# Four graph layers on one core: the first graph's neighbours with six slots by products and seven gathered, its weight folds and last sums in another order

### What is the reference?

```python
# layer 0, as in the reference: h is [8, 1024, 128], adj is [8, 1024, 1024]
h = relu(layernorm(x))
scores = where(adj != 0, -arange(N), -inf)
vals, idx = top_k(scores, 25)                    # the first 25 neighbours in order
feats = where(vals > -inf, h[idx], -inf)
agg = feats.max(axis=2)
agg = where(degree <= 25, maximum(agg, 0), agg)
x = x + relu(concat([h, agg]) @ W0 + b0)
# layer 1: x = x + softmax(mask(leaky(src_i + dst_j))) @ Wh
# layer 2: x = x + relu(softmax(mask(leaky(q k^T / sqrt(128)))) @ hW)
# layer 3: as layer 1, with 8 heads
```

### Which lines change?

- `EARLY` goes from 8 to 7: in the first graph seven slots of each tile are gathered, and `DENSE` = 13 - 7 = 6 passes of `dense` fetch the rest.
- x is loaded ahead of the adjacency; its moments, deviation and shift come ahead of the search, and its normalisation ahead of six of the eight mask rows.
- In the counting, tiles 4 to 7 take one product with the sum of the masks of tiles 0 to 3 (made on VectorE) in place of four products.
- The folds of the weights of later layers leave the stretch ahead of and within the counting, on TensorE and VectorE, and stand behind the first passes of `dense`; `list_chosen` and `turn_chosen` move one pass later.
- In the join, the last tile's sum and one part of the next graph's search stand within the first half; `keep_warm` runs 0 and 4 matmuls ahead of the two turns in place of 8 and 40.

```diff
-EARLY = 8
+EARLY = 7
...
+        mask_sum = picked[:, T - 1, :]
...
-        FIRST_BANKS, NEXT_BANKS = (ps_n[:, :], ps_m[:, :]), (ps_e[:, 2, :], ps_e[:, 3, :])
+        FIRST_BANKS, NEXT_BANKS = (ps_a[:, 0, :], ps_a[:, 1, :]), (ps_e[:, 2, :], ps_e[:, 3, :])
...
-            load_adj(0, 0)
             load_x(0)
-            for q in (1, 2, 3):
+            for q in range(4):
                 load_adj(0, q)
...
             act.wait_ge(consts, 14)
-            for t in range(HALF):
+            for f in range(2):
+                next_deviation(0, f)
+            for t in range(0, 2):
                 far_row(0, 0, t)
             for f in range(2):
-                next_deviation(0, f)
-            for f in range(2):
                 next_norm(0, f, True)
-            for t in range(HALF, T):
+            for t in range(2, T):
                 far_row(0, 0, t)
...
                     pe.matmul(o, before_b[:, :], mask_t[:, j, c], start=True, stop=False)
-                    for i in range(j):
+                    if j >= HALF:
+                        pe.wait_ge(mask_sum_ready, 3)
+                        pe.matmul(o, ones_b[:, :], mask_sum[:, c], start=False, stop=False)
+                    for i in range(HALF if j >= HALF else 0, j):
                         pe.matmul(o, ones_b[:, :], mask_t[:, i, c], start=False, stop=False)
...
             for s in range(DENSE):
                 dense(s)
                 if s == 0:
+                    pe.wait_ge(setup_v, 10)
+                    for i in range(2):
+                        pe.matmul(ps_m[:, i * C:i * C + C], qk_w[:, i, :], ww_turned, start=True, stop=True)
...
+                if s == 1:
+                    pe.wait_ge(setup_v, 11)
+                    pe.matmul(folded[:, 0:C], mq, mk, start=True, stop=True)
...
                     list_chosen(0)
-                if s == 1:
+                if s == 2:
                     turn_chosen(0)
+            pe.wait_ge(setup_v, 17)
             pe.wait_ge(chosen_t_ready, 1)
             pe.wait_ge(dense_max_ready, DENSE)
             for f in range(2):
-                keep_warm(8 if f == 0 else 40, ps_e[:, 3, :])
+                keep_warm(0 if f == 0 else 4, ps_e[:, 3, :])
                 next_turn(0, f)
...
+            for f in range(2):
+                next_moments(0, f, nxt0)
+            for f in range(2):
+                next_shift(0, f)
             parts0 = iter(SEARCH_PARTS)
             for part in range(HALF + 3):
                 search(0, 0, nxt0, *next(parts0))
...
             for part in range(HALF + 3):
                 search(0, 0, nxt0, *next(parts0))
                 if part == 1:
+                    for j in range(1, HALF):
+                        dve.wait_ge(mask_t_ready, j + 1)
...
+                        dve.tensor_tensor(mask_sum, mask_t[:, 0, :] if j == 1 else mask_sum, mask_t[:, j, :], ALU.add)\
+                            .then_inc(mask_sum_ready, 1)
+                if part == 2:
                     dve.wait_ge(h0_part_ready, 1)
...
                 next_over(0, f)
+                if f == 0:
+                    search_next(1)
+                    reduce(0, nxt0, T - 1)
                 next_finish(0, f)
                 first_moments(0, f, nxt0)
                 layer_shift(0, 0, f)

             pick(0, range(T))
+            attention_weights()
             reduce(0, nxt0, 0)
-            choose(0, 0, nxt0)
...
                 if s == 1:
-                    list_over(0, 0)
+                    score_weights()
+                    choose(0, 0, nxt0)
...
-                search_next((0, 1, 2, 2, 2)[s])
+                if s == 2:
+                    list_over(0, 0)
+                    folded_weights()
+                search_next((0, 0, 2, 2, 1, 1)[s])
+            reduce_over(0, nxt0)
+            reduce(0, nxt0, T - 2)
             keep_most(DENSE - 1)
-            reduce(0, nxt0, DENSE)
-            reduce_over(0, nxt0)
             begin(0)
-            for t in range(T - 2, T):
-                reduce(0, nxt0, t)
             begin(1)
```

More of the change, by code:

```diff
@@ L300, in graph_layers_kernel @@
         stored = sem("stored")
+        mask_sum_ready = sem("mask_sum_ready")
         place_counted = sem("place_counted")
@@ L1138, in _ @@
             pe.wait_ge(consts, 14)
-            pe.wait_ge(weights_in, N_WEIGHTS)
-            pe.matmul(ps_e[:, 3, 0:2], w1_sb[:, :], a1_sb[:, :], start=True, stop=True).then_inc(setup_pe, 1)
-            pe.transpose(ps_e[:, 2, 0:C], ww_sb[:, :], ident[:, :]).then_inc(setup_pe, 1)
             next_turn_features(0, FIRST_BANKS)
@@ L1146, in _ @@
             turn_mask(0, 0, 1)
+            pe.wait_ge(weights_in, N_WEIGHTS)
+            pe.matmul(ps_m[:, 400:402], w1_sb[:, :], a1_sb[:, :], start=True, stop=True)
+            pe.transpose(ps_m[:, 2 * C + 2:3 * C + 2], ww_sb[:, :], ident[:, :]).then_inc(setup_pe, 1)
+            pe.wait_ge(h0_t_ready, 2)
             count_places(0)
             turn_mask(0, 0, 2)
[L1150 to L1164, removed]
             for j in range(1, T):
@@ L1168, in _ @@
                     turn_mask(0, 0, j + 2)
-            pe.wait_ge(setup_v, 17)
             rank(0)
@@ L1176, in _ @@
                 if s == 0:
+                    pe.wait_ge(setup_v, 10)
+                    for i in range(2):
+                        pe.matmul(ps_m[:, i * C:i * C + C], qk_w[:, i, :], ww_turned, start=True, stop=True)
+                        last = pe.matmul(ps_m[:, 2 * C + i:2 * C + i + 1], qk_w[:, i, :], cols[:, 0:1],
+                                         start=True, stop=True)
+                    last.then_inc(setup_pe, 1)
+                if s == 1:
+                    pe.wait_ge(setup_v, 11)
+                    mq, mk, cq, ck = qk_turned[:, 0, :], qk_turned[:, 1, :], cols[:, 1:2], cols[:, 2:3]
+                    folded = ps_m[:, 2 * C + 2:3 * C + 5]
+                    pe.matmul(folded[:, 0:C], mq, mk, start=True, stop=True)
+                    pe.matmul(folded[:, C:C + 1], mk, cq, start=True, stop=True)
+                    pe.matmul(folded[:, C + 1:C + 2], mq, ck, start=True, stop=True)
+                    pe.matmul(folded[:, C + 2:C + 3], cq.broadcast_to([P, P]), ck, start=True, stop=True)                        .then_inc(setup_pe, 1)
                     list_chosen(0)
-                if s == 1:
+                if s == 2:
                     turn_chosen(0)
+            pe.wait_ge(setup_v, 17)
             pe.wait_ge(chosen_t_ready, 1)
@@ L1355, in reduce @@
                 if nb == 0:
[L1356 to L1359, removed]
+                    fold(rows[:, 0:3 * C], rows[:, 0:3 * C], rows[:, 3 * C:6 * C]).then_inc(v_next, own.one())
+                    dve.wait_ge(v_next, own.value)
+                    fold(rows[:, 0:C], rows[:, 0:C], rows[:, C:2 * C]).then_inc(v_next, own.one())
+                    fold(rows[:, 2 * C:3 * C], rows[:, 2 * C:3 * C], rows[:, (EARLY - 1) * C:EARLY * C])\
+                        .then_inc(v_next, own.one())
+                    dve.wait_ge(v_next, own.value)
+                    fold(agg[:, t, :], rows[:, 0:C], rows[:, 2 * C:3 * C]).then_inc(agg_ready, 1)
                     return
@@ L1731, in _ @@
             dve.tensor_scalar(ident_big[:, :], ident[:, :], -MASKED / FAR, None, ALU.mult).then_inc(sv, 1)
+            dve.tensor_copy(identh[:, :], ident[:, :]).then_inc(sv, 1)
+            for f in range(2):
+                next_moments(0, f, nxt0)
+            for f in range(2):
+                next_shift(0, f)
             parts0 = iter(SEARCH_PARTS)
@@ L1734, in _ @@
                 search(0, 0, nxt0, *next(parts0))
[L1735 to L1779, removed]
@@ L1782, in _ @@
                 if part == 1:
+                    for j in range(1, HALF):
+                        dve.wait_ge(mask_t_ready, j + 1)
+                        if j > 1:
+                            dve.wait_ge(mask_sum_ready, j - 1)
+                        dve.tensor_tensor(mask_sum, mask_t[:, 0, :] if j == 1 else mask_sum, mask_t[:, j, :], ALU.add)\
+                            .then_inc(mask_sum_ready, 1)
+                if part == 2:
                     dve.wait_ge(h0_part_ready, 1)
@@ L1789, in _, with attention_weights @@
                 .then_inc(h0_parts_done, 1)
+            def attention_weights():
+                dve.wait_ge(weights_in, N_WEIGHTS)
+                for k in range(2):
+                    dve.tensor_tensor(a3_prod, wcat[1][:, 0:C].rearrange("p (h f) -> p h f", h=HEADS),
+                                      a3_sb[:, k * HD:(k + 1) * HD].unsqueeze(1).broadcast_to([P, HEADS, HD]),
+                                      ALU.mult).then_inc(sv, 1)
+                    dve.wait_ge(sv, 4 + 2 * k)
+                    dve.tensor_reduce(wcat[1][:, C + k * HEADS:C + (k + 1) * HEADS], a3_prod, AX.X, ALU.add)\
+                        .then_inc(sv, 1)
+                    dve.wait_ge(sv, 5 + 2 * k)
+                dve.wait_ge(setup_pe, 1)
```

(22 more changed lines are left out.)

### What does the profiler show before the change?

How to read it: one execution, slowest core, us unless ns; L and a number is a source line. 1 busy time by engine, 2 the same in 40 slices (tenths; PEclk the granted TensorE clock), 3 DMA queues, 4 the chain that set the end, 5 groups by cost and what they waited for, 6 DMA issues and landing times.

```text
span 1719.1 us, 35732 instructions
## 1 busy us (share of the span) xinstructions
PE 1450.1 (84%) x13909; PEld 1062.7 (62%) x13909; DVE 1382.0 (80%) x4059; ACT 1191.7 (69%) x1611; POOL 961.9 (56%) x922
## 2 busy tenths in 40 slices
PE   4986887989798887989879896989879897889976
PEld 3444665766476765766657764767657665658655
DVE  6865878988798887988799987988789875984478
ACT  5403478956698487975698577984789556983686
POOL 3777675665755577555766757555766657300000
PEclk8998998989989998989989899989989899999998
DMA  6442344132611326122521325113431124000000
GB/s 225 118 56 50 105 86 80 41 93 52 126 36 41 99 47 124 39 63 73 102 63 35 102 51 125 38 38 98 75 80 42 44 50 52 22 14 1 1 1 14
DMA packets 72634, 111.83 MB, mean 65 GB/s; under 512 B 16099, under 2 KB 50022, under 8 KB 72422
## 3 DMA queue, kind: packets, MB, share of 16 engines
q0 software_dynamic: 28416, 58.25, 19.5%
q1 hardware_dynamic: 44006, 50.95, 9.2%
HBM read 100.75 MB, written 8.39 MB: 63 GB/s over the span
## 4 chain that ended last, share of the span: by engine, by line
PE 42%; DVE 32%; ACT 16%; issue 6%; POOL 2%; DMA 0%; POOLq 0%; DVEq 0%; another core or an unknown queue 0%; ACTq 0%
PE ps_a L1106 7%; DVE pos L1480 6%; PE ps_m L1067 5%; PE ps_e L1040 4%; ACT pos L643 4%; ACT vp_sb L629 4%; PE ps_m L1094 4%; PE ps_a L994 3%; PE ps_e L914 3%; DVE best_in L1244 3%; PE ps_a L1059 3%; DVE v_sb L1555 3%; DVE gathered L1347 3%; ACT h L570 3%; DVE vp_sb L1464 2%
## 5 line engine op out<-in xcount | busy, mean ns | idle before, releaser
L468 POOL DMA_INDIRECT gathered<-feature_table,idx x792 | 834.1, 1053 | 416.4 <-issue 242.1
L643 ACT ACTIVATE pos<-ps_e,big_dst 128x1024 bf16<-128x1024 f32 x544 | 557.6, 1184 | 30.8 <-DVE pos L1488 15.5
L1480 DVE TENSOR_TENSOR pos<-pos,mask_t 128x1024 bf16<-128x1024 bf16 x504 | 318.1, 687 | 0.2 <-ACT pos L643 0.2
L1106 PEld LDWEIGHTS ps_a<-vp_sb,pos 128*128 128x128 bf16 x4096 | 214.7, 104 | 33.8 <-DVE pos L1480 20.2
L1106 PE MATMUL ps_a<-vp_sb,pos 128*128 128x102 bf16 x4096 | 229.5, 220 | 0.7 <-DVE pos L1476 0.7
L462 POOL TENSOR_TENSOR all_out<-all_out,recip 128x1024 f32<-128x1024 f32 (+1 forms) x8 | 15.0, 1871 | 306.7 <-DVE recip L1574 306.7
L914 PE MATMUL ps_e<-h_t,src_bc 128*128 128x512 f32 x288 | 139.3, 606 | 0.0
L1526 DVE CUSTOM_DVE_ANT_0 pos<-ps_e,pos 128x1024 f32<-128x1024 f32 x64 | 78.1, 1221 | 75.7 <-ACT pos L712 64.0
L1067 PE MATMUL ps_m<-pos 128*128 128x128 f32 x1024 | 125.4, 276 | 8.5 <-DVE xres L1538 8.5
L1040 PE MATMUL ps_e<-h_t,v_sb 128*128 128x512 f32 x256 | 131.9, 597 | 0.0
L994 PE MATMUL ps_a<-vp_sb,pos 128*128 128x129 bf16 x1536 | 110.2, 231 | 24.0 <-DVE vp_sb L1464 19.9
(11 more groups left out here) (237 smaller groups left out, 2611.1 us busy)
## 6 DMA issues: line engine op xcount, KB each, us to landing
adj_sb<-in_adj SPq DMA_DIRECT2D x30, 1024.0 KB, 17.2
gathered<-feature_table,idx POOLq DMA_INDIRECT x792
xin<-in_x SPq DMA_DIRECT2D x8, 512.0 KB, 9.3
x<-in_x SPq DMA_DIRECT2D x8, 512.0 KB, 4.0
feature_table<-h SPq DMA_DIRECT2D x8, 512.0 KB, 5.4
out_x<-xres SPq DMA_DIRECT2D x7, 512.0 KB
pos<-in_adj SPq DMA_DIRECT2D x2, 1024.0 KB, 11.3
over_rows<-feature_table,over_idx POOLq DMA_INDIRECT x96, 5.3
```

The source lines that it names most:

```text
L468: pool.indirect_dma_start(out=out, out_offset=None, in_=tables[parity], in_offset=bass.IndirectOffsetOnAxis(ap=index, axis=0)).then_inc(do ...
L643: act.activation(pos[:, head % 2, j, :], wide_e[head % 2 if g else 1], ACT.Relu, bias=big_dst[:, j, head:head + 1], scale=STEEP).then_inc( ...
L1106: last = pe.matmul(tiles_a[:, t, 0:6 * W], pos[:, head % 2, j, rows(t)], vp[1][:, j, head, :, :].rearrange("p k w -> p (k w)"), start=Fals ...
L1480: dve.tensor_tensor(here, here, mask_t[:, j, :], ALU.min).then_inc(pos_ready, 1)
```

### What were the times without the change?

| | before |
|---|---|
| median of 3 runs | 1720.44 us (1720.27 to 1720.47) |
| the profiled execution's own time | 1720.83 us |
| its span in the profile | 1719.1 us |
| mean granted TensorE clock, share of full | 0.938 |
| PE busy | 1450.1 us (84%) |
| VectorE busy | 1382.0 us (80%) |
| ScalarE busy | 1191.7 us (69%) |
| GpSimd busy | 961.9 us (56%) |
| granted clock at 30 to 40 / 40 to 110 / 110 to 120 / 120 to 130 / 130 to 140 | 0.54 / 1.00 / 0.89 / 0.94 / 1.00 |
| granted clock at 140 to 160 / 160 to 180 / 180 to 200 | 0.88 / 0.78 / 1.00 |

### What was expected?

Gathers and products bound the first graph's join, gathers ending last. Eight gathers less take 10.6 us off, the join's new order gives some back: gain about 5.4 us, less perhaps half a microsecond for the clock, 1715.5 us, between 1711 and 1720.5.

### Did it help?

About level: a run takes 0.3% less time than it did.

| | before | after |
|---|---|---|
| median | 1720.45 us (1720.14 to 1722.21, 10 runs) | 1716.34 us (1713.49 to 1718.71, 10 runs) |
| ratio to before | | 0.997, 95% interval 0.9962 to 0.9977 |
| span of the profiled execution | 1719.1 us | 1717.0 us |
| mean granted TensorE clock | 0.938 | 0.938 |
| GpSimd: first gather begins | 27.99 | 28.19 |

The kernel became faster by 4.1 us, 0.3%, with an interval of 0.23% to 0.38%. Up to the last gather 9.8 us are gained (131.65 to 121.87); behind it, at the second half's residual sum, 3.0 us are left (139.41 to 136.39). Most of the case is in that difference. The profiled execution of the kernel after is the slowest of its ten (1718.71 us).

A forecast was written before the change was run, and what follows sets the result against it.

The forecast's parts named there:

- 5.4 us of gain: First graph's join, ahead of the first attention layer: the forecast gain left after the new order gives some back, about 5.4 us.
- half a microsecond for the clock: TensorE at the join: with fewer warming matmuls the low clock may take half a microsecond back.
- What the change gains: GpSimd's gathers before the join: one slot less removes eight gathers, 10.6 us off, the last landing near 121 instead of 131.6.
- 1.33 us for a gather: GpSimd in the first graph: 76 gathers from 28.0 to 131.6, at about 1.33 us each.
- the last sum ending near 124: Join: about 5 us of steps behind the products, a 2.5 us leftover search part, then the last tile's sum, near 124.
- Room for the sixth pass: TensorE's products: 20 us of slack; one pass more adds 10.4 us; start 49.5, six passes and 3 us of folds, end 115.
- What the new order costs: Join on ScalarE: the second half's copy stands behind the first half's normalisation, near 128.5 instead of 133.9.
- What the low clock costs: TensorE at the join: fewer warming matmuls let the low clock take perhaps half a microsecond back.
- 6.2 us were allowed: Join: from the second half's copy on ScalarE to the residual sum it takes 6.2 us as before.
- its slower case: TensorE idles between the strands, falls to the low clock, and later products double, some 8 us: 1723.5 us; slower: 0.10.

### Why was the prediction right, and which term of it was too small?

The prediction forecast 1715.5 us, between 1711 and 1720.5; the median is 1716.34 us, 4.1 us less than before. The main cause of the gain is that eight gathers fewer let the join's last sum begin 9.8 us sooner, once the products had room for one more pass; the new join gives 6.8 us of that back. In each half of the join TensorE turns the maxima, ScalarE copies them, TensorE spreads the further slots' maxima to their nodes and runs the linear step, and VectorE adds the result to x (the residual sum).

That the forecast came within 0.9 us of the median is in part luck. At the join it had 5.4 us of gain less half a microsecond for the clock, 4.9 us, and the profile shows 3.0 us there. The other 1.1 us of the median's gain are accounted for by no run.

**What the change gains (confirmed).** The prediction held that the gathers end last before, that eight fewer take 10.6 us off, and that this is the gain. The sum of the last gathered tile moved from 131.65 to 121.87 us, 9.8 us. With eight slots gathered again and everything else of the change kept, it came back to 131.85, TensorE idled for 20.56 us, and the kernel took 1730.13 us against 1722.35 us of the kernel before. The eight gathers taken out of the strand that ended last are the main cause of the gain. The forecast's 1.33 us for a gather divides the time between the first start and the last by 76; there are 75 steps between them, of 1.35 us, so that eight would be 10.8 us. In the kernel after the step is 1.36 us, and the first gather begins 0.2 us later. The gathers were to land near 121 with VectorE behind them, the last sum ending near 124; it ended at 123.29, and its wait for the gathers was 0.33 us.

**Room for the sixth pass (confirmed).** The products were to start at 49.5 and end at 115; they started at 49.12 and ended at 113.70. The folds between the passes took 1.8 us where 3 were allowed. The rest of the change was needed: the kernel before, with only the slot moved over, took 1723.08 us against 1722.35 us, a ratio of 1.0004 (0.9994 to 1.0014). There the products ended at 119.61, VectorE came to the sums of the last two tiles only behind the first half's work (131.61, without a wait for a gather), and the 40 warming matmuls of the old join then held the second half for another 3.0 us.

**What the new order costs (confirmed in place and about in size).** The last tile's sum now stands in the first half, and the second half's copy behind the first half's normalisation; the copy was put at 128.5 and began at 127.62 us. From the last tile's sum to that copy it takes 5.75 us where it took 2.22, so 3.5 us are given back here. With the copy placed ahead of the normalisation on ScalarE it takes 3.80 us, so 1.95 us of the 3.5 were the normalisation's. The other 1.6 us are read from the trace of that kernel and were not taken away in any run: the turn waits for VectorE's first residual sum (2.16 us behind the start of the last tile's sum, 1.53 before), and the copy for the first half's moments and deviation.

**What the low clock costs (the step that failed).** "With fewer warming matmuls the low clock may take half a microsecond back", and 6.2 us were allowed from the second copy to the end of the residual sum, as before. The clock took 3.2 us in place of that half microsecond: from the copy to the start of that sum it is 8.77 us, where it was 5.54. The prediction had seen that TensorE would idle between the strands, but kept that for its slower case at 8 us, and half a microsecond for the likely one. After the four warming matmuls TensorE waited 1.33 us, worked 0.63 and 0.60 us and then waited 3.15 us for the copy; the granted clock was 0.80 from 120 to 130 us and 0.69 from 130 to 140, and the spread took 2.08 in place of 1.12 us. With 10 and 16 warming matmuls around the second turn the clock was 1.00 there and the same stretch took 5.51 us; that kernel took 1713.98 us against 1722.35 us of the kernel before.

So 9.8 us of gain in the gathers, less 3.5 for the order and 3.2 for the clock (6.76 unrounded), leave the 3.0 us by which the second residual sum of the profiled execution comes sooner.

The matmuls there run at the lower of the clock's two levels, 1.2 and 2.4 GHz: a 512-column warming matmul in the low stretch takes 0.43 us (two in 0.85) against 0.22 us (40 in 8.80). The Trainium skill, page "TensorE: Matmul & The Clock Gate", section "Wait — 56ns, not 53.3ns?", puts back-to-back matmuls of 512 columns at 426.7 ns when the array is cold and 215.7 ns when warm; this case's traces agree with both.

**What stays open.** The run's median gained 4.1 us and, measured again, 5.6 us, more than the 3.0 and 4.0 us by which the two profiled executions are ahead at the join. With the copy placed ahead of the normalisation the median gained 10.3 us and the join of its profile 5.0. Behind the join the profiles differ by themselves: from the first graph's second residual sum to the second graph's first projection (TensorE's first matmuls of an attention layer, L926) they took 204.2 to 206.9 us in the eight profiles. And from there to the projection of the second graph's last layer, over two attention layers, it took 115.3 us in the first profile of the change (granted clock 0.95 from 430 to 462 us) against 112.8 before, and 112.9 in the second profile of the change (clock 1.00 there). Differences of this size between single executions could make the spread of single times, from 1713.49 to 1718.71 us; this was not tested. Which part of the last 1 to 2 us of the gain is the join's and which the later clock's was not told apart. Nor was each part of the earlier start (x loaded first, the sum of masks, the folds moved, the shorter warming) tried alone.

### What carries over to other kernels?

When two strands meet, look for the one that the join waits for, shift work only as far as the other strand has slack, and make that slack first: here neither the shift alone (ratio 1.0004) nor the rest of the change alone (1.0039) was faster. Then read the join itself from the moment when the last input lands, since an engine that serves its halves in a fixed order (ScalarE here) can put the late half behind work of the early one. Warming matmuls are part of such an order: too many stand in the way (3.0 us in the kernel before with the slot moved), too few let the clock fall (3.2 us in the change), so set their number anew whenever the wait that they fill changes.

### What did the runs show of the hardware?

- A gather of 128 rows costs GpSimd 0.94 us and a pause of 0.30 us at its best, and 1.35 us on the mean in the kernel before: (128.93 - 27.99) / 75, from the first start to the last. The time shown for it is not the time of the data: in the kernel after the last one is busy from 119.21 for 0.94 us, and its data are there 2.64 us after its start by the chain of waits, at 121.85. The Trainium skill, page "Perfetto Trace Analysis", section "DMA Instruction — SWDGE (GPSIMD)", says that the profiler's end is that of the generation of descriptors and not of the data's move; these two rows agree in that the data come 1.7 us behind the end shown.
- The counting ran in part at the low clock. In the kernel before, TensorE's first work stands at 18.59 us, and its matmuls of 512 columns took 0.43 us from 26.94 until about 39 us (granted clock 0.54 from 30 to 40). In the kernel after, TensorE's first work stands at 12.25, and they took 0.43 us from 22.93 to about 27 us and again from 40.8 to about 43.8, behind a wait of 3.89 us (granted clock 1.00 from 30 to 40, 0.59 from 39.8 to 44). What made the low stretches shorter was not tested.
- That wait, for a mask, was not foreseen: ScalarE's splitting of the features waits 4.17 us for VectorE, which makes the sum of masks first, and the mask stands behind the splitting. At the start of the products it cost nothing that the trace shows: the first pass waited 0.32 us for its first mask on VectorE (48.56), which stands behind the search and the third part of the features, and the counting had ended.
